# Attention's projection jobs at other steps of the unit: second key half, both query halves, values

## What was changed

The second key half moves from the end of the third step to the end of the second. The second query half moves from the start of the fourth step to the end of the third, and from bank 6 to bank 7. The fourth step keeps the two value jobs.

```diff
@@ -1071,15 +1071,16 @@
         JOB_PLAN = {(0, EARLY): (("t0", 1), ("t1", 1), ("g0", -3), ("g1", -3)),
                     (1, EARLY): (("k0", 1),),
                     (2, MID): (("f0", -1), ("f1", -1)),
-                    (2, LATE): (("q0", 1), ("k1", 1)),
-                    (3, EARLY): (("q1", 1), ("v0", 1), ("v1", 1))}
+                    (1, LATE): (("k1", 1),),
+                    (2, LATE): (("q0", 1), ("q1", 1)),
+                    (3, EARLY): (("v0", 1), ("v1", 1))}
 
         def jobs_at(i, m, where):
             return [(j, i + o) for j, o in JOB_PLAN.get((m, where), ())
                     if has(i + o, G if j[0] == "g" else 0, U_ALL)]
 
         def job_bank(j):
-            return 6 if j == "q1" else 6 + int(j[1])
+            return 6 + int(j[1])
```

## The computation

```python
q = (x @ W_Q + b_Q).reshape(bs, S, h, dk).transpose(0, 2, 1, 3)
k = (x @ W_K + b_K).reshape(bs, S, h, dk).transpose(0, 2, 1, 3)
v = (x @ W_V + b_V).reshape(bs, S, h, dk).transpose(0, 2, 1, 3)
scores = jnp.einsum('bhqd,bhkd->bhqk', q, k) / jnp.sqrt(jnp.asarray(dk, x.dtype))
scores = jnp.where(mask, scores, -jnp.inf)
p_attn = jax.nn.softmax(scores, axis=-1)
out = jnp.einsum('bhqk,bhkd->bhqd', p_attn, v)
out = out.transpose(0, 2, 1, 3).reshape(bs, S, D)
return out @ W_O + b_O
```

## Where the time went without the edit

| | |
|---|---|
| median of three runs | 952.45 us (948.6 to 960.03) |
| the profiled execution: its own time / its span | 950.64 us / 948.9 us |
| TensorE matmul busy | 719.6 us (76%) |
| VectorE busy | 599.6 us (63%) |
| ScalarE busy | 381.9 us (40%) |
| GpSimd busy | 383.6 us (40%) |
| TensorE busy from 560 to 600, 600 to 640, 640 to 680, 680 to 720 us | 35.02, 34.80, 34.95, 35.81 us |
| granted TensorE clock in these stretches | 1.00, 1.00, 0.96, 0.96 |

### One profiled run, no edit

The page is one execution under the profiler, slowest core; times in us unless marked ns, Lnnn a source line. Parts: engine busy times, 40 slices in busy tenths (PEclk is TensorE's granted clock), DMA queues, the critical chain, the costliest instruction groups (busy, mean ns, idle before and its releaser), DMA issues. The chain is left out here.

```text
span 948.9 us, 22686 instructions
## 1 busy us (share of the span) xinstructions
PE 719.6 (76%) x7296; PEld 532.8 (56%) x7297; DVE 599.6 (63%) x2121; ACT 381.9 (40%) x1039; POOL 383.6 (40%) x405
## 2 busy tenths in 40 slices
PE   5999988873200999993588898888888898408997
PEld 2445545543200888883255666566666666308996
DVE  0179789888630667674567676667888857513453
ACT  0112212212110455451476667676665553004553
POOL 0213476666671455553112111121334535742444
PEclk9999989985555999997699999999999987557999
DMA  9955556200023788872211300000000001157882
GB/s 369 368 203 204 215 227 240 67 19 18 25 63 114 189 230 219 223 220 53 61 47 24 135 2 2 2 2 3 3 3 25 25 16 34 41 156 195 227 223 77
DMA packets 58921, 108.47 MB, mean 114 GB/s; under 512 B 10003, under 2 KB 36035, under 8 KB 55627
## 3 DMA queue, kind: packets, MB, share of 16 engines
q1 hardware_dynamic: 46224, 86.67, 29.1%
q0 software_dynamic: 8064, 15.99, 5.4%
q10 hardware_dynamic: 4539, 4.60, 1.6%
HBM read 89.66 MB, written 17.55 MB: 113 GB/s over the span
## 5 line engine op out<-in xcount | busy, mean ns | idle before, releaser
L448 PE MATMUL ps<-arena,wp 128*128 128x512 f32 (+1 forms) x304 | 143.4, 616 | 11.5 <-DMA wp<-in_wp 11.5
L319 POOL TENSOR_SCALAR spread<-mv 104x5 f32<-104x5 f32 x40 | 9.7, 242 | 309.2 <-DVE mv L306 309.0
L976 PE MATMUL ps<-arena 128*128 128x128 f32 x896 | 123.5, 282 | 0.2 <-ACT arena L1008 0.2
L976 PEld LDWEIGHTS ps<-arena 128*128 128x128 f32 x896 | 112.0, 196 | 2.0 <-issue 1.0
L954 POOL DMA_INDIRECT results<-arena,row_of x72 | 69.6, 967 | 81.1 <-DVE arena L1055 80.8
L984 PE MATMUL ps<-down_w,arena 128*128 x608 | 96.6, 293 | 7.0 <-issue 3.1
L448 PEld LDWEIGHTS ps<-arena,wp 128*128 128x128 f32 (+1 forms) x304 | 57.1, 197 | 74.0 <-issue 69.6
L831 POOL DMA_INDIRECT slots<-rowbuf,slot x80 | 83.0, 1037 | 28.6 <-issue 20.1
L984 PEld LDWEIGHTS ps<-down_w,arena 128*128 128x128 f32 x608 | 77.6, 192 | 16.9 <-issue 14.3
L967 PE MATMUL ps<-ident,arena 128*128 128x128 f32 x112 | 31.8, 286 | 67.5 <-DMA arena<-slots 66.6
L1039 DVE SCALAR_TENSOR_TENSOR arena<-ps,arena 128x128 f32<-128x128 f32 x144 | 43.9, 347 | 51.4 <-ACT arena L1014 49.8
(11 more groups left out here) (196 smaller groups left out, 1505.8 us busy)
## 6 DMA issues: line engine op xcount, KB each, us to landing
arena<-in_xa SPq DMA_DIRECT2D x24, 1536.0 KB, 9.2
arena<-in_up SPq DMA_DIRECT2D x112, 258.0 KB
arena<-slots SPq DMA_DIRECT2D x40, 129.0 KB
arena<-slots SPq DMA_DIRECT2D x72, 65.0 KB
arena<-results SPq DMA_DIRECT2D x16, 260.0 KB
down_w<-in_down SPq DMA_DIRECT2D x1, 2048.0 KB, 9.6
slots<-rowbuf,slot POOLq DMA_INDIRECT x80
wp<-in_wp ACTq DMA_DIRECT2D x3, 384.0 KB, 17.4
```

Of the source, the lines that this page charges most:

```text
L448: last = pe.matmul(ps[:, par, :], wp[0:rows_n, c, :], xs[0:rows_n, par, c, :], start=(c == 0), stop=(c == KF))
L976: last = pe.matmul(ps[:, bank + r % 2, at * ET:(at + 1) * ET], up_w[:, r, f * D:(f + 1) * D], rowsT[:, r % 2, :], start=True, stop=True)
```

## A guess before measuring

TensorE was taken to set the pace, with most of the rest two waits on ScalarE. Eight units at -0.35 us and eight at -0.94 gave about -10 us; with the second layer about halved, -6 us: 947 us, range 939 to 957.

## Measured

The edit cost 2.5% of the run time.

The changed kernel takes 977.75 us (median of 4, 976.51 to 977.99) against 952.52 us before (median of 4, 948.6 to 960.03): a ratio of 1.0253, 95% interval 1.0189 to 1.0316. It is slower by 25.2 us. The profiled execution has 977.7 us, its span 975.9 us.

What follows compares the result with a forecast made beforehand.

Steps and rivals of the forecast that it cites:

- the values' wait for the second query half: Fourth step: the values' matmuls wait for that half's eviction; taken as gone, saving 1.59 us a first-layer unit, 2.18 second-layer.
- the delay of the turn behind the key half's eviction: Third step: the turn of the probabilities starts 1.94 us later in the first layer, about 1.9 in the second.
- the likeliest case: Whole kernel: 947 us, about 6 us gained; within 1% of the time before had chance 0.68.
- the rival that it named: Second layer: VectorE's chain takes back the fourth step's gain, delayed exponentials paid in full; about 959 us, no chance of its own.
- The first layer's sum: Per unit of eight images: 1.94 - (0.7 + 1.59) = -0.35 us, 0.7 being the key half's matmuls leaving the fourth step.
- The second layer's sum: Per unit of eight images: 1.94 - (0.7 + 2.18) = -0.94 us, of which about half was counted.
- little slack for VectorE's normalization after the third step: Second layer, before the next unit's transposes: little slack left, so about half of that layer's gain was counted.
- 18 to 19 us a unit: Attention of the kernel before: a unit of eight images, 16 units in all, takes this long in four steps.

## Looking back

### Why the prediction was wrong

The forecast was 947 us, a small gain, within 939 to 957; measured were 977.75 us, slower by 2.5%.

- **The main cause: TensorE's clock.** The new plan puts ScalarE's eviction of the second key half directly ahead of the third step's exponentials. In the first layer TensorE then stands idle for 2.27 us in one piece in each unit, and the granted clock falls to about half for the 3.5 us behind it. A unit takes 20.48 us instead of 18.97. Over the attention of both layers the same matmuls were busy for 23.0 us longer than before, and TensorE's idle time grew by only 0.7 us. With matmuls of constants put into that idle stretch, and ScalarE's work and the plan left as they were, the clock stayed at 1.00 in the first layer, the unit took 18.85 us, and the kernel 964.42 instead of 977.75 us. With the second layer's new wait for VectorE filled as well it took 947.31 us. So 30 us hung on idle stretches that the fillings closed, more than the whole loss of 25.2 us. The Trainium skill, TensorE: Matmul & The Clock Gate, section "HAM oscillation — how this bites in real kernels", describes a loop in which TensorE waits about 3 to 5 us for a DMA in every round and so starts every round at the half clock. The first layer of this trace agrees in kind, with 0.55 of full clock from 604.5 to 608 us behind the wait; here the wait is for ScalarE, and 2.27 us were enough.
- **The step that failed.** The prediction added up waits as if an idle microsecond cost one microsecond wherever it stood, with the clock at nothing. It removed the values' wait for the second query half and added the delay of the turn behind the key half's eviction. Before, a unit's idle time in the first layer came in two pieces, 0.95 and 1.26 us, and the clock was 1.00; the change merged them into one of 2.27, nearly the same total, and the clock fell. Neither the likeliest case nor the rival that it named had the clock in it.
- **The first layer's sum** of waits was near: forecast -0.35 us a unit, measured 18.85 - 18.97 = -0.12 us with the clock held up. The turn's delay was read at 1.94 us and came out at 1.84. But the values' wait was taken from a unit at the layer's end, 1.59 us; in the seven before it was 1.25 or 1.26 us. With 1.26 the same sum gives 1.94 - (0.7 + 1.26) = -0.02 us: as waits alone the plan is about neutral there.
- **The second layer's sum** was too hopeful. The forecast expected little slack for VectorE's normalization after the third step and kept half the gain. In fact the transposes of the normed tokens waited 12.1 us in all where it had been 0.4, up to 3.17 us at once. The clock over the second layer's work was 0.85 against 0.92 before, and of the 10.8 us that it lost, 10.0 were matmuls that ran longer. With the wait for VectorE filled too, the time fell by another 17.1 us. The rival, that VectorE's chain takes back the gain while the delayed exponentials are paid in full, gave 959 us, as it priced only the waits.
- **The kernel before** was taken as one of 18 to 19 us a unit. That holds in the first layer. In the second its units took 20.0 to 28.2 us, some of them already at a lowered clock (0.89 from 691 to 797 us), so the sum left out what the clock cost there before the change, too.
- **The two halves of the change pull apart.** The gain from the query half's move was rightly seen: with it alone (and the key half behind it at the end of the third step) the kernel took 939.76 us, faster by 1.5%. The key half's move alone gave 982.41 us, slower by 3.2%. There a unit in the first layer took 20.12 us even where the clock stayed at 1.00, 1.15 more than before, and 21.5 to 29.9 where it fell. The forecast judged only the sum of both moves; the query half's gain doesn't need the key half's move.

Two things stay open. The fillings also closed stretches in which the kernel before lost clock, and that kernel was not run with its own waits filled, so how much of the 17.1 us belongs to the change is not shown. And the runs don't show what makes the clock fall behind one idle stretch and not behind another of the same length.

### What to carry to other kernels

When work is moved between slots of a pipeline, don't add up a TensorE wait by its sum alone: look at the longest idle stretch that the new order makes, because two short waits at full clock (here 0.95 and 1.26 us) can be cheaper than one of the same total. Where jobs on another engine set TensorE's waits, see that a long one (here the four activations of a key half) doesn't come directly in front of what TensorE waits for next. To tell a cost of the clock from a cost of the wait, first compare TensorE's busy and idle time over the same work in both traces: more busy time for the same matmuls is the clock's. Then fill the idle stretch with throw-away matmuls that end inside it, and size them from a run first.

### What the runs showed that was not expected

- The length of the idle stretch alone does not decide whether the clock falls. In the run with the key half alone moved, stretches of 2.26 us came ahead of turns at 595.31 and 616.83 us; the clock was 0.60 after the first and 1.00 after the second. In the kernel before, the values' matmuls waited 2.18 us in each of six units in a row; they then took 1.15 us at 635.90 and 677.18 us, and 1.56 to 1.97 us the other four times. In the changed kernel the clock fell in each unit of the first layer.
- With its idle stretches filled as far as 0.34 us, TensorE does more matmuls (154.8 us busy of 160 instead of 142.1) and the kernel is faster by 13.3 us.
- One call of a 128x256 matmul in float32 appears as two matmuls in the trace. Eight calls in a row took 3.72 us, four 1.99 us: 0.23 to 0.25 us for each matmul of the trace.
